# A new order of attention events among the steps of a transposed graph layer, on one NeuronCore

## The edit

Only the lists that set the order change. In `EVENTS`, single transposes and scores stand between graph pieces where pairs stood; LN1A, LN1B, CB and X1T come earlier against them; LN2A stands behind C1, LN2B directly ahead of J0, and TR(2, 0) no longer follows S(2, 3) directly. The step that held XS (ScalarE's rounding of the next input) and J0 is split in two, and K stands ahead of the step with J0, as before, but with KL, TR(2, 0) and S(3, 0) behind it. `LATE_EVENTS` is reordered in the same manner.

```diff
 EVENTS = [
-    ("HORNER", 0, 0), ("UT", 0, 0), ("PV", 0, 0), ("PV", 1, 0), ("PV", 2, 0), ("PV", 3, 0), ("LN1A", 0, 0),
-    ("HORNER", 1, 0),
-    ("TR", 0, 0), ("TR", 0, 1), ("S", 1, 0), ("S", 1, 1), ("OT", 0, 0),
-    ("HORNER", 2, 0),
-    ("TR", 0, 2), ("TR", 0, 3), ("S", 1, 2), ("S", 1, 3), ("LN1B", 0, 0),
-    ("HORNER", 3, 0), ("X1T", 0, 0),
-    ("TR", 1, 0), ("TR", 1, 1), ("S", 2, 0), ("S", 2, 1), ("CB", 0, 0),
-    ("HORNER", 4, 0), ("Q", 1, 0), ("QL", 1, 0), ("TR", 1, 2), ("TR", 1, 3),
-    ("HORNER", 5, 0), ("S", 2, 2), ("S", 2, 3), ("TR", 2, 0), ("TR", 2, 1), ("K", 2, 0), ("KL", 2, 0), ("LN2A", 0, 0),
-    ("HORNER", 6, 0),
-    ("S", 3, 0), ("S", 3, 1), ("TR", 2, 2), ("TR", 2, 3), ("S", 3, 2), ("S", 3, 3),
-    ("HORNER", 7, 0), ("LN2B", 0, 0),
-    ("HORNER", 8, 0), ("V", 3, 0),
-    ("TR", 3, 0), ("TR", 3, 1), ("S0", 0, 0), ("S0", 0, 1),
-    ("HORNER", 9, 0),
-    ("TR", 3, 2), ("TR", 3, 3), ("S0", 0, 2), ("S0", 0, 3),
+    ("HORNER", 0, 0), ("UT", 0, 0), ("S", 1, 0), ("PV", 0, 0), ("PV", 1, 0), ("PV", 2, 0), ("PV", 3, 0),
+    ("TR", 0, 0), ("LN1A", 0, 0), ("S", 1, 1), ("OT", 0, 0), ("TR", 0, 1), ("LN1B", 0, 0), ("HORNER", 1, 0),
+    ("HORNER", 2, 0), ("TR", 0, 2), ("CB", 0, 0), ("TR", 0, 3), ("X1T", 0, 0), ("S", 1, 2), ("S", 1, 3),
+    ("HORNER", 3, 0), ("S", 2, 0), ("S", 2, 1), ("Q", 1, 0), ("S", 2, 2), ("TR", 1, 0), ("S", 2, 3),
+    ("TR", 1, 1), ("QL", 1, 0), ("HORNER", 4, 0), ("LN2A", 0, 0), ("TR", 1, 2), ("HORNER", 5, 0), ("K", 2, 0),
+    ("TR", 1, 3), ("KL", 2, 0), ("TR", 2, 0), ("S", 3, 0), ("HORNER", 6, 0), ("LN2B", 0, 0), ("HORNER", 7, 0),
+    ("TR", 2, 1), ("S", 3, 1), ("HORNER", 8, 0), ("HORNER", 9, 0), ("S", 3, 2), ("TR", 2, 2), ("S", 3, 3),
+    ("TR", 2, 3), ("HORNER", 10, 0), ("TR", 3, 0), ("S0", 0, 0), ("TR", 3, 1), ("S0", 0, 1), ("TR", 3, 2),
+    ("V", 3, 0), ("S0", 0, 2), ("TR", 3, 3), ("S0", 0, 3),
 ]
 LATE_EVENTS = [
...
 HORNER = [
-    [("Z", 1)], [("XT", 0)], [("Z", 2)], [("C", 2)], [("C", 1)], [("YT", 0)], [("XS", 0), ("J", 0)], [("C", 0)],
-    [("YT", 1)], [("J", 1)],
+    [("Z", 1)], [("XT", 0)], [("Z", 2)], [("C", 2)], [("C", 1)], [("YT", 0)], [("XS", 0)], [("J", 0)], [("C", 0)], [("YT", 1)], [("J", 1)],
 ]
```

## The program it belongs to

```python
h = jnp.einsum('bnd,ed->bne', x, fc_in_w) + fc_in_b
def euler_step(h, _):
    ax = jnp.einsum('nm,bmd->bnd', adj_mx, h)
    f = alph * 0.5 * (ax - h) + h @ w_eff - h + x0
    return (h + dt * f, None)
h, _ = jax.lax.scan(euler_step, h, None, length=8)
x = layernorm(x + h)
q, k, v = split(x @ W)                       # 4 heads of 32
scores = q @ k.T / sqrt(32) + where(adj == 0, -inf, 0)
out = softmax(scores) @ v
x = layernorm(x + out)
```

## Where the time went without the edit

| | |
|---|---|
| time, median of 3 runs | 883.13 us (882.33 to 886.28) |
| profiled execution | 885.88 us, span 884.1 us |
| granted TensorE clock, mean over the span | 0.923 |
| TensorE matmuls busy | 730.8 us (83%) |
| VectorE busy | 447.4 us (51%) |
| ScalarE busy | 406.6 us (46%) |
| GpSimd busy | 71.1 us (8%) |

### Profiler output for the unedited kernel

The page is one execution under the profiler, slowest core; times in us unless marked ns, Lnnn a source line. Parts: engine busy times, 40 slices in busy tenths (PEclk is TensorE's granted clock), DMA queues, the critical chain, the costliest instruction groups (busy, mean ns, idle before and its releaser), DMA issues.

```text
span 884.1 us, 12334 instructions
## 1 busy us (share of the span) xinstructions
PE 730.8 (83%) x3793; PEld 542.5 (61%) x3793; DVE 447.4 (51%) x1280; ACT 406.6 (46%) x903; POOL 71.1 (8%) x85
## 2 busy tenths in 40 slices
PE   5978989979888888988788896988889798787874
PEld 4756767656656656666556665665666566565543
DVE  5441364554545454553645555463545546355755
ACT  2112355545435454553545454453545445355662
POOL 4000100010100101010000101010010101000100
PEclk9999998989899898989999899989899998999888
DMA  2000113012030301103030211103020110303020
GB/s 86 1 12 1 45 46 78 0 44 54 3 94 0 92 3 48 47 15 80 0 95 0 67 28 44 51 0 95 0 74 21 50 46 8 77 1 79 21 69 24
DMA packets 37183, 35.35 MB, mean 40 GB/s; under 512 B 7584, under 2 KB 24352, under 8 KB 37152
## 3 DMA queue, kind: packets, MB, share of 16 engines
q1 hardware_dynamic: 37152, 34.96, 15.2%
HBM read 5.57 MB, written 4.19 MB: 11 GB/s over the span
## 4 chain that ended last, share of the span: by engine, by line
PE 57%; DVE 15%; issue 11%; SPq 6%; ACT 5%; DMA 3%; DVEq 1%; ACTq 0%; POOLq 0%; POOL 0%
PE psE L706 8%; PE psL L609 7%; PE psL L610 7%; PE psL L611 7%; PE psO L717 6%; DVE Sm L851 6%; SPq L341 5%; PE psS L620 5%; PE psM L680 4%; DMA Ks<-kl 3%; ACT E L458 2%; DVE ET L884 2%; DVE x L839 2%; DVE y L839 2%; PE psL L603 2%
## 5 line engine op out<-in xcount | busy, mean ns | idle before, releaser
L458 ACT ACTIVATE E<-Sm,negmax 128x512 f32<-128x512 f32 x256 | 182.9, 716 | 183.1 <-DVE negmax L851 183.1
L851 DVE CUSTOM_DVE_ANT_0 Sm<-psS,mask 128x512 f32<-128x512 f32 x256 | 166.2, 685 | 68.5 <-PE psS L620 65.6
L706 PE MATMUL psE<-ident,E 128*128 128x128 f32 x960 | 134.3, 286 | 45.6 <-ACT E L458 45.3
L706 PEld LDWEIGHTS psE<-ident,E 128*128 128x128 f32 x960 | 117.5, 148 | 68.6 <-issue 47.4
L620 PE MATMUL psS<-Ks,Qs 96*128 96x512 f32 x256 | 100.0, 459 | 62.3 <-DMA Ks<-kl 51.7
L884 DVE COPY ET<-psE 128x512 f32<-128x512 f32 x120 | 82.4, 687 | 131.0 <-PE psE L706 131.0
L620 PEld LDWEIGHTS psS<-Ks,Qs 96*128 96x128 f32 x256 | 42.7, 196 | 79.9 <-issue 41.7
L395 POOL TENSOR_TENSOR rstd<-var,minus_half 128x4 f32<-128x4 f32 x32 | 32.2, 1008 | 715.7 <-DVE var L834 715.7
L820 DVE TENSOR_TENSOR z<-psL,z 128x512 fp32r<-128x512 f32 x48 | 33.1, 691 | 102.3 <-ACT z L451 102.3
L506 ACT ACTIVATE ET<-psE 128x512 f32<-128x512 f32 x120 | 70.8, 590 | 16.1 <-PE psE L706 16.1
L609 PE MATMUL psL<-PTh,Yh 128*128 128x512 f32 x128 | 74.1, 579 | 2.9 <-DVE Yl L820 2.8
(11 more groups left out here) (137 smaller groups left out, 997.2 us busy)
## 6 DMA issues: line engine op xcount, KB each, us to landing
Qs<-qh SPq DMA_DIRECT2D x128, 64.0 KB, 2.0
Ks<-kh SPq DMA_DIRECT2D x128, 64.0 KB, 2.0
xin<-in_x_dram SPq DMA_DIRECT2D x16, 256.0 KB, 2.8
Qs<-ql SPq DMA_DIRECT2D x64, 64.0 KB, 2.0
Ks<-kl SPq DMA_DIRECT2D x64, 64.0 KB, 2.0
out_dram<-y SPq DMA_DIRECT2D x16, 256.0 KB, 2.3
E<-in_adj_dram SPq DMA_DIRECT2D x4, 256.0 KB, 3.5
W_sb<-in_L_gnn_W_dram SPq DMA_DIRECT2D x1, 192.0 KB, 3.4
```

Of the source, the lines that this page charges most:

```text
L458: nc.scalar.activation(E[:, h % 2, i, :], Sm[:, i % 2, :], ACT.Exp, scale=-1.0, bias=negmax[:, h * NT + i:h * NT + i + 1], accum_out=sums[ ...
L706: last = nc.tensor.transpose(e_bank(horner, i)[:, t * P:(t + 1) * P], E[:, n % 2, t, i * P:(i + 1) * P], ident[:, :])
L851: V_.tensor_tensor_reduce(out=Sm[:, i % 2, :], in0=psS[i % 2][:, :], in1=mask[:, i, :], scale=-SCALE, scalar=3e38, op0=ALU.add, op1=ALU.mi ...
```

## A guess before measuring

TensorE was taken to bound the steady part; removed waits and slowed matmuls less new idle time gave 8.0 us per period, 112 us over 14 periods, so 883 less 112 is about 771 us, 8 times in 10 between 745 and 812.

## Measured

The kernel now needs 18.6% less time.

The changed kernel takes 720.12 us (median of 4 runs, 717.12 to 720.77) against 883.1 us: a ratio of 0.8142, with a 95% interval of 0.8112 to 0.8172. That is 163 us less, where 112 us had been forecast.

What follows compares the result with a forecast made beforehand.

Steps and rivals of the forecast that it cites:

- The main cause: TensorE's two recurring idle places: head 0's first score waiting for stacked keys, 3.7 us, head 2's transposes for an exponential, 3.2 us.
- The longer wait: At head 0's first score, S0(0,0): 3.7 us each, 51.7 us in all, waiting for the stacked keys; forecast to go.
- The third: At x1T's transposes for LN1B: a smaller wait of 0.9 us, which should go too.
- The cover for the keys: Between LN2B and S0(0,0): C0, YT1, J1 and eight attention units, roughly 10 us of matmuls, so the keys are there first.
- waits of this length cost about another 2 us per period: Behind the long wait some nine matmuls take 0.43 us instead of 0.24; removing this saves about 2 us per period.
- new idle time: At J0 and J1 after their joins, and at S(2,2): 1.5 to 2 us of new TensorE waits per period.
- The cover at J0: Work ahead of J0 after its join: only 1.4 us of cover, as at J1, hence some new idle time.
- The ends: The parts of the kernel that run the other list: taken as unchanged.
- The sum: Per period 3.7 + 3.2 + 0.9 + 2 - 1.8 is 8.0 us; 14 periods give 112 us.
- The strongest way to the other side: In-order ScalarE and VectorE queues block TensorE at joins, five 1.7 us waits per period: about 889 us; slower given 0.03.

## Looking back

### Why the prediction was right in direction and wrong in size

**The main cause was named rightly.** TensorE bounds the steady part, and the old order had made it stand idle at two places in every period; these waits and the slowed matmuls behind them are what the new order removed. Over twelve periods TensorE's idle time fell by 8.3 us per period and its busy time by 4.05 us, together the whole 12.4 us by which a period shrank (50.9 to 38.5 us). The longer wait came through a queue: the store of y stands ahead of the stacking of queries and keys in SyncE's in-order queue, so the late second half of layer norm 2 held back the keys for the next graph's first score. Put back alone in the new order, by moving only that half behind J1, it took the kernel from 720.1 to 814.6 us. The other came from scores directly ahead of the transposes that need their exponentials: with those two scores moved back alone the kernel took 797.3 us. The third, of x1T's transposes, went too. By windows, the idle time of TensorE over twelve periods fell from 100.8 to 0.7 us; forecast had been the removal of 7.8 us per period, measured were 8.3 us. Most of that difference is the wait for the keys: its 3.7 us were a mean over 14 waits that took in a short one at the end, and in the twelve periods it took 3.9 us.

The cover for the keys had been counted as C0, YT1, J1 and eight attention units, roughly 10 us of matmuls. The new list has seven such units there, and in the trace after 8.3 us pass from the end of J0 to the score. The keys were in time all the same, because y is written while J0 still runs: from the start of y to the score pass 9.6 us, and the keys need 7.0.

**The term that was mis-sized most: the clock.** The step "waits of this length cost about another 2 us per period" counted the slowed matmuls behind one of the two waits. Behind the other they were slowed as well, in 10 of its 14 cases. In the kernel before, 4.5 us from the end of a wait on, by windows: behind the wait for the keys, behind x1T's wait, and behind the exponential's wait,

```profile
450.61:455.11 4.50, 4.50 (x13) 3.63 (x14) 1.31 (x4) 1.52 (x4) 0.00 (x0) 0.66 0.42 103
473.06:477.56 4.50, 4.50 (x28) 3.96 (x29) 2.77 (x7) 2.85 (x7) 0.00 (x0) 1.00 0.00 0
483.72:488.22 4.50, 4.50 (x15) 3.14 (x16) 1.47 (x3) 1.71 (x3) 0.00 (x0) 0.62 0.00 0
```

The granted clock is the column before the last two. It fell to the lower of the engine's two levels (1.2 of 2.4 GHz, 0.43 us instead of 0.24 us for a matmul over 512 columns) after both of the long waits shown, and stayed up after the wait of 1.0 us. Over twelve periods TensorE's busy time fell by 48.6 us, 4.05 us per period, twice what was forecast. The two runs that put the waits back one at a time show the same price by itself: 1.9 us of busy time behind each wait for the keys, 2.35 us behind each wait for the exponential. That is 4.25 us together, near the 4.05 us.

The Trainium skill ("TensorE: Matmul & The Clock Gate", section "HAM oscillation — how this bites in real kernels") describes this: a wait that comes back in every round of a loop lets the clock gate fall, and every round starts slow. The trace before agrees in the main: the clock fell behind every wait for the keys in these periods, though not behind every one for the exponential, and was 0.92 in the mean over them; without the waits, after, it was 1.00.

**The term that did not come: new idle time.** The step "1.5 to 2 us of new idle time" per period at J0, J1 and S(2, 2) was wrong: idle time over the twelve periods is 0.06 us per period. The cover at J0 had been taken as 1.4 us. In the trace after, 2.0 us of matmuls lie between YT0 and J0, of which the key projection K takes 0.86 us; the low part of YT0 is ready by then. At J1 the cover is 1.7 us, and a weight load waits 0.3 us for `Yl`, which leaves TensorE idle for less than 0.1 us.

**The ends** were taken as unchanged. The other list indeed gave next to nothing; the 5.3 us ahead of the first PV and most of the 11.9 us behind the last of the twelve periods belong to iterations that walk `EVENTS`, and the 14 periods of the sum had included them.

**The sum.** Forecast were 7.8 of idle time plus 2 of clock less 1.8 of new waits, 8.0 us per period; measured were 8.3 plus 4.05, 12.4 us. The error of 4.4 us per period is 2.05 us of clock, 1.75 us of waits that never came and 0.5 us of idle time. The low end of the range, 745 us, left no room for both of the first two. The strongest way to the other side, in-order queues that block TensorE at each join, did not happen; by its own figures (five waits of 1.7 us in place of the 8.0 us) it comes to 890 us, not 889.

**What the forecast passed over.** The early place of the layer norm's second half needs an early first half. In the old order, the second half moved up alone took 874.0 us against 880.4 us: it then stood behind the first in VectorE's queue, waited there 1.2 us for GpSimd's root and held up two maxima, and a score waited 3.4 us instead. With both halves moved up the old order took 813.2 us against 883.0 us. The new order has this: the first half runs under C1, and the root is ready when the second half's turn comes.

### What to carry to other kernels

When TensorE waits for a transfer, look at what stands ahead of it in the in-order queue that issues it, and follow that back; here a store that nobody was in a hurry for held the copies of the keys, and the remedy was to move the work that the store waits for, with all that this work waits for in turn. Price a recurring wait of TensorE by its idle time and by the slowed matmuls behind it, each wait for itself: here the second was a third of the gain. Between a producer with a chain over several engines (scores, maximum, exponential) and its consumer on TensorE, count the matmul time in between from rows, since that is what hides the chain.

### What the runs showed of the hardware

Whether the granted clock falls behind a wait isn't certain. It fell more often behind longer waits, but the length alone doesn't decide it. Read from the windows of 4.5 us from the end of each wait on: behind waits of 0.7 to 1.0 us (x1T, the kernel before) it fell in 0 of 14 cases; behind 1.3 us (the old order with TR(2, 0) and TR(2, 1) late) in 5 of 13; behind 2.65 us (S(2, 3) alone late) in 8 of 14; behind the exponential's wait of 3.1 to 3.3 us in the kernel before in 10 of 14, and behind the 3.1 us of the two late scores in 14 of 14; behind the waits for the keys, 3.5 to 5.2 us before and 5.0 to 5.4 us with LN2B late, in all 13 each. The waits stand in different places, with different work around them, and no run here varied the length by itself. The kernel with waits of 2.65 us scattered more (766 to 775 us) than the new order (717 to 721 us), and its time went with the clock: 0.975 over the span of the shortest run, 0.960 over that of the longest.

VectorE's normalisation into y took 2.27 us instead of 1.11 us where GpSimd's subtraction for `Xl` (1.26 us) ran beside it, in the old order with LN2B early alone. With both halves early it took 2.10 us, again beside `Xl` (1.29 us, started 0.04 us earlier). One of its four pieces took 1.3 us there instead of 0.34 us, about the length of GpSimd's instruction. The Trainium skill ("SBUF — State Buffer", section "Who interferes with whom") tells of a port pair that VectorE, in some of its modes, and GpSimd hold exclusively for a whole instruction; the lengths agree with that, and no run here shows the port itself. In the new order the normalisation takes 1.11 us, and `Xl` runs behind it (405.57 us, y from 404.03 us).
